# The first layer of a perceiver kernel in half searches tile by tile, with its context made in passes on ScalarE and GpSimd

**Trace summary.** The page is one execution under the profiler, slowest core; times in us unless marked ns, Lnnn a source line. Parts: engine busy times, 40 slices in busy tenths (PEclk is TensorE's granted clock), DMA queues, the critical chain, the costliest instruction groups (busy, mean ns, idle before and its releaser), DMA issues.

```text
span 805.1 us, 19934 instructions
## 1 busy us (share of the span) xinstructions
PE 620.8 (77%) x7375; PEld 267.9 (33%) x7375; DVE 735.7 (91%) x1721; ACT 665.5 (83%) x774; POOL 464.2 (58%) x272
## 2 busy tenths in 40 slices
PE   1576768776877778887878888788878759999598
PEld 0221213454542233332323333233333224444243
DVE  6979999999874799999999999999999999999852
ACT  3898986443569999999999899999999978999711
POOL 3000006160329999999999999999999960000000
PEclk9975678796759999999999899999999999999879
DMA  6343453000423315050432505043150524650001
GB/s 220 119 163 142 148 186 124 2 3 39 172 84 137 144 75 216 3 217 31 191 132 86 218 3 217 30 191 143 75 216 3 217 105 168 238 216 2 27 1 52
DMA packets 20060, 95.80 MB, mean 119 GB/s; under 512 B 7573, under 2 KB 12705, under 8 KB 15882
## 3 DMA queue, kind: packets, MB, share of 16 engines
q1 hardware_dynamic: 19978, 94.59, 30.4%
HBM read 90.13 MB, written 2.88 MB: 116 GB/s over the span
## 4 chain that ended last, share of the span: by engine, by line
DVE 33%; PE 23%; ACT 15%; issue 13%; POOL 10%; DMA 2%; SPq 1%; DVEq 1%; POOLq 0%; ACTq 0%
PE psG L1444 11%; POOL hot L579 10%; DVE idx L684 9%; DVE val L679 8%; ACT hot L1102 8%; DVE left L681 6%; ACT junk L1152 4%; PE psG L1488 4%; PE psK L1216 3%; DVE xnT L858 3%; DVE gst L855 1%; DMA pts_dram<-hot 1%; SPq L348 1%; DVE st L629 1%; ACT spread L983 1%
## 5 line engine op out<-in xcount | busy, mean ns | idle before, releaser
L1444 PE MATMUL psG<-hot,fcur 128*32 128x512 bf16 x6144 | 379.5, 395 | 91.5 <-ACT hot L1102 52.6
L579 POOL TENSOR_SCALAR hot<-spread,stepb 128x2048 uint8<-128x2048 f16 x216 | 421.9, 1977 | 15.2 <-DMA fcur<-feat 15.2
L1102 ACT ACTIVATE hot<-spread,stepb 128x2048 uint8<-128x2048 f16 x200 | 388.4, 1994 | 1.1 <-POOL hot L570 1.1
L1444 PEld LDWEIGHTS psG<-hot,fcur 128*32 128x32 bf16 x6144 | 156.8, 99 | 315.0 <-issue 68.9
L684 DVE FIND_INDEX8 idx<-val,key 128x8 uint32<-128x512 f32 x256 | 170.6, 686 | 0.0
L679 DVE MAX8 val<-left 128x8 f32<-128x512 f32 x192 | 122.7, 681 | 0.0
L858 DVE TENSOR_REDUCE xnT<-psG 128x512 f32 (+1 forms) x128 | 86.9, 679 | 20.2 <-ACT junk L1152 20.1
L681 DVE MATCH_REPLACE8 left<-val,left 128x512 f32<-128x512 f32 x128 | 85.6, 677 | 0.0
L1216 PE MATMUL psK<-pts 4*128 4x512 f32 x128 | 71.6, 682 | 18.1 <-DMA pts<-pts_dram 18.0
L845 DVE TENSOR_SCALAR hot<-spread,pos 128x2048 bf16<-128x2048 f16 x96 | 66.3, 747 | 0.1
L526 POOL COPY spread<-wkv 128x512 f32<-128x512 f32 x1 | 0.6, 609 | 113.1 <-DMA hot<-in_L_attn_Wo 113.1
(11 more groups left out here) (257 smaller groups left out, 565.0 us busy)
## 6 DMA issues: line engine op xcount, KB each, us to landing
spread<-idx_dram SPq DMA_DIRECT2D x16, 4096.0 KB, 11.8
spread<-in_ctx SPq DMA_DIRECT2D x16, 1024.0 KB, 4.8
fcur<-feat SPq DMA_DIRECT2D x16, 96.0 KB, 13.1
x<-in_x SPq DMA_DIRECT2D x1, 1024.0 KB, 5.4
hot<-in_L_attn_Wo SPq DMA_DIRECT2D x1, 1024.0 KB
hot<-in_L_attn_mask SPq DMA_DIRECT2D x1, 1024.0 KB, 5.8
hot<-in_L_attn_weight SPq DMA_DIRECT2D x1, 1024.0 KB, 8.1
key<-max_dram SPq DMA_DIRECT2D x16, 64.0 KB, 2.0
```

The lines of the kernel that those rows point to most:

```text
L579: pool.tensor_scalar(low_bytes(i % 2, m), spread[:, slot, RG * D * i:RG * D * (i + 1)], SAT, stepb[:, m:m + 1], ALU.mult, ALU.add).then_in ...
L1102: act.activation(low_bytes(i % 2, m), spread[:, slot, RG * D * i:RG * D * (i + 1)], ACT.Identity, bias=stepb[:, m:m + 1], scale=SAT).then_ ...
L1444: mm = pe.matmul(psG[F * j:F * j + F, i % 4, :], fcur[:, slot, part, m, :], hot[:, i % 2, m, D * j:D * j + D], start=(part == 0 and m == O ...
```

**Timings so far.**

| | us |
|---|---|
| time, median of 3 runs (805.78 to 807.13) | 806.96 |
| the profiled execution's own time | 807.1 |
| its span, first to last instruction | 805.1 |
| busy: TensorE / VectorE / ScalarE / GpSimd | 620.8 / 735.7 / 665.5 / 464.2 |
| one pass of ScalarE over a context block (lines 983, 987, 992) | 2.08, 1.99, 1.99 |
| one GpSimd pass 128x2048, float16 to uint8 (line 579) | 1.977 |
| one context matmul 128x512 bf16 (lines 1297, 1298), 128 in all | 0.556, 0.551 |
| mean granted TensorE clock, share of full speed | 0.896 |

**Reference program.**

```python
def fake_quant(x, scale, zp):
    q = jnp.clip(jnp.round(x / scale + zp), 0.0, 255.0)
    return (q - zp) * scale
# x (16, 32, 512), ctx_4096 (16, 512, 512)
x = x + fake_quant(layernorm(x)) @ fake_quant(ctx_4096)          # first layer
x = x + latent_attention(layernorm(x))                           # 32 heads
x = x + lora_experts(layernorm(x))                               # top 2 of 4
# neighbours: 32 nearest of 512 points, taken from two rows of the context
xyz = ctx_4096[:, 0:2, :]
idx = top_k(-pairwise_distance(xyz), 32)                         # per batch, per point
g = layernorm(x)[batch, :, idx] @ W.T + b                        # gathered features
x = x + max_over_32(relu(batch_norm(g)))
x = x + layernorm(x) @ block_masked_weight.T
x = x + scale * (excitatory_inhibitory(layernorm(x)) @ kernel)
```

**Change tried.** LAG goes from 4 to 2. In the first layer each tile comes with one half search instead of two, so batches 0 and 1 are searched there and not batches 0 to 3. In the gather stage 14 batches have the form with searches and two the form without. The order of the halves in it is turned: half 1 of batch g+2 and then half 0 of batch g+3. The context is scaled on ScalarE (Relu), clamped and rounded on GpSimd, and centred on ScalarE for even blocks and on GpSimd for odd ones. The quantising of x is spread over ScalarE and VectorE, tile by tile. The transposes of weights and the products of attention weights go between the blocks of tiles 1, 2 and 3; `q1T` has two buffers. Loads and waits on the DMA queue follow this order, and the scalars' loads are issued from ScalarE's queue.

```diff
--- before.py
+++ after.py
...
-LAG = 4
+LAG = 2
...
-HOT_BEFORE = {0: 0, 3: 1, 6: 2, 8: 3}
+SEARCHED = (0, 3, 6, 8, STEPS)
+REST = (LEFT, LEFT + 2, LEFT + 4, LEFT + 6, STEPS)
 MAX_AFTER = 2
 INH_SCALE = float(np.float32(-0.8 / (1.0 - 0.8)))
...
-        q1T = space(11264, 256, BF16).rearrange("p (c n) -> p c n", c=KC)
+        q1T = space(11264, 512, BF16).rearrange("p (a c n) -> p a c n", a=2, c=KC)
...
-            def next_tile(t):
-                load_pts(t + 1)
-                for j in range(JB):
-                    sp.wait_ge(ctx_up, t * JB + j + 1)
+            def next_tile(t, pieces):
+                for j in pieces:
+                    sp.wait_ge(ctx_up[j % 2], t * 2 + j // 2 + 1)
                     load_ctx(t + 1, j)
-            with sp.Fori(0, NT - 2) as t:
-                next_tile(t)
-                store_idx(t)
-            next_tile(NT - 2)
+            load_pts(1)
+            next_tile(0, range(JB))
             chunks = "(c p) n -> p c n"
             load("attn", wq[:, :, :], wq_in.rearrange(chunks, p=P))
...
+            pool.wait_ge(qc_up, 3)
+            def round_ctx(t, j):
+                pool.wait_ge(ctx_scaled, t * JB + (j + 1))
+                pool.tensor_scalar(raw[:, j], raw[:, j], QMAX, ROUND, ALU.min, ALU.add).then_inc(ctx_rounded, 1)
+            def centre_ctx(t, j):
+                pool.wait_ge(ctx_rounded, t * JB + (j + 1))
+                pool.wait_ge(ctx_mm, t * JB + (j + 1))
+                pool.tensor_scalar(q2[:, j % 2], raw[:, j], -1.0, ROUND + QMAX, ALU.mult, ALU.add).then_inc(ctx_up[1], 1)
+            def round_context(t):
+                round_ctx(t, 1)
+                round_ctx(t, 2)
+                centre_ctx(t, 1)
+                round_ctx(t, 3)
+                if t < NT - 1:
+                    round_ctx(t + 1, 0)
+                centre_ctx(t, 3)
+            round_ctx(0, 0)
+            for t in range(NT - 1):
+                round_context(t)
             pool.wait_ge(wt_sb, 3)
             pool.wait_ge(ld["attn"], 16 * (8 + KC))
             pool.tensor_copy(wkvx, wkv[:, :, :].unsqueeze(2).broadcast_to([P, KC, H, DKV]))
             pool.tensor_copy(bvx[:, :, :], bvT[:, :].unsqueeze(2).broadcast_to([P, KC, P]))
             pool.tensor_tensor(wvx[:, :, :, :], wvT[:, :, :].unsqueeze(2).broadcast_to([P, KC, H, DKV]),
                                head16[:, :, :].unsqueeze(3).broadcast_to([P, KC, H, DKV]), ALU.mult).then_inc(wvx_up, 1)
+            round_context(NT - 1)
...
-            layernorm(0)
-            dve.wait_ge(xn_up[0], NT)
-            for t in range(NT):
-                i = dve.tensor_scalar(xn[:, t, :], xn[:, t, :], qc[:, 0:1], sc[:, 1:2], ALU.mult, ALU.add)
-            link(i)
-            for t in range(NT):
-                i = dve.tensor_scalar(xn[:, t, :], xn[:, t, :], 0.0, QMAX, ALU.max, ALU.min)
-            link(i)
-            for t in range(NT):
-                dve.tensor_scalar(q1[:, t, :], xn[:, t, :], ROUND, qc[:, 4:5], ALU.add, ALU.add).then_inc(q1_up, 1)
-            for t in range(NT):
-                dve.wait_ge(q1_up, t + 1)
-                i = dve.tensor_reduce(rowsum[:, t:t + 1], q1[:, t, :], AX.X, ALU.add)
-            link(i)
+            def clamp_and_round(t):
+                dve.wait_ge(q1_scaled, t + 1)
+                dve.tensor_scalar(xn[:, t, :], xn[:, t, :], QMAX, ROUND, ALU.min, ALU.add).then_inc(q1_round, 1)
+            for t in range(NT):
+                stats(0, t)
+            for t in range(NT + 1):
+                if t < NT:
+                    normalise(0, t)
+                if t:
+                    clamp_and_round(t - 1)
+            dve.wait_ge(q1_up, NT)
             link(dve.tensor_scalar(rowterm[:, :], rowsum[:, :], qc[:, 11:12], qc[:, 10:11], ALU.mult, ALU.add))
             def search_step(b, half, k):
...
-            with dve.Fori(0, NT) as t:
-                for half in range(2):
-                    for k in range(STEPS):
-                        search_step(t, half, k)
+            for t in range(NT):
+                for k in range(STEPS):
+                    search_step(t // 2, t % 2, k)
                 dve.wait_ge(ctx_mm, t * JB + (JB + 2))
                 dve.tensor_scalar(u1, psG[:, 1, :], qc[:, 8:9], None, ALU.mult).then_inc(fin1, 1)
...
-            def two_batches(g, last, first_ones=False, turns=False):
+            def two_batches(g, last, first_ones=False, turns=False, ends_here=False):
                 for slot in range(2):
                     dve.wait_ge(idx_ld, (g + slot) * 32 + 32)
                     before = last and not (turns and slot == 0)
                     for i in range(NG):
-                        half, first = i // (NG // 2), i % (NG // 2)
...
                         if last:
                             continue
-                        if first_ones and not slot:
-                            if LEFT + i < STEPS:
-                                first_search(1, LEFT + i, LEFT + i + 1)
+                        if half == 0 and slot and ends_here:
                             continue
-                        at = sorted(HOT_BEFORE)
-                        for k in range(at[first], (at + [STEPS])[first + 1]):
-                            search_step(g + (slot + LAG), half, k)
+                        if first_ones and not slot and half:
+                            first_search(1, REST[first], REST[first + 1])
+                            continue
+                        for k in range(SEARCHED[first], SEARCHED[first + 1]):
+                            search_step(g + (slot + LAG + (1 - half)), half, k)
             two_batches(0, False, True)
-            with dve.Fori(1, LAST // 2) as pair:
+            with dve.Fori(1, LAST // 2 - 1) as pair:
                 two_batches(pair * 2, False)
+            two_batches(LAST - 2, False, ends_here=True)
             two_batches(LAST, True, turns=True)
-            two_batches(LAST + 2, True)
             gather_stats(B - 1, 1, True)
             as_sums(B - 1, B, True)
...
                 act.wait_ge(ld_ctx[j], t * 16 + 16)
                 act.activation(raw[:, j], raw[:, j], ACT.Relu, bias=sc[:, 3:4], scale=qc[:, 1:2]).then_inc(ctx_scaled, 1)
-            def round_ctx(t, j):
-                act.wait_ge(ctx_scaled, t * JB + (j + 1))
-                act.activation(raw[:, j], raw[:, j], ACT.Identity, bias=qc[:, 2:3]).then_inc(ctx_rounded, 1)
             def centre_ctx(t, j):
                 act.wait_ge(ctx_rounded, t * JB + (j + 1))
                 act.wait_ge(ctx_mm, t * JB + (j + 1))
-                act.activation(q2[:, j % 2], raw[:, j], ACT.Relu, bias=qc[:, 3:4], scale=-1.0).then_inc(ctx_up, 1)
+                act.activation(q2[:, j % 2], raw[:, j], ACT.Identity, bias=qc[:, 3:4], scale=-1.0).then_inc(ctx_up[0], 1)
+            for i, a in enumerate((s1_in, z1_in, s2_in, z2_in, es_in)):
+                act.dma_start(sc[:, i:i + 1], a.partition_broadcast(P)).then_inc(ld["scales"], 16)
+            act.wait_ge(ready, 1)
             root(0)
-            act.wait_ge(ready, 1)
             act.preload_act_table(ACT.Relu)
             act.wait_ge(qc_up, 3)
-            scale_ctx(0, 0)
-            round_ctx(0, 0)
-            for i in range(4):
+            def first_keys(i):
                 act.wait_ge(key_ps, i + 1)
                 act.activation(key[:, i, :], psK[:, i % 2, :], ACT.Copy).then_inc(key_sb, 1)
+            def scale_x(t):
+                act.wait_ge(xn_up[0], t + 1)
+                act.activation(xn[:, t, :], xn[:, t, :], ACT.Relu, bias=sc[:, 1:2], scale=qc[:, 0:1]).then_inc(q1_scaled, 1)
+            def centre_x(t):
+                act.wait_ge(q1_round, t + 1)
+                act.activation(q1[:, t, :], xn[:, t, :], ACT.Identity, bias=qc[:, 4:5],
+                               accum_out=rowsum[:, t:t + 1]).then_inc(q1_up, 1)
+            def turned_x(t):
+                act.wait_ge(q1t_ps, t + 1)
+                act.activation(q1T[:, t % 2].rearrange("p c n -> p (c n)"), psM[:, 0:D // 2].bitcast(BF16), ACT.Copy).then_inc(q1t_sb, 1)
+            for t in range(NT + 1):
+                if t < NT:
+                    scale_x(t)
+                if t:
+                    centre_x(t - 1)
+            scale_ctx(0, 0)
             scale_ctx(0, 1)
-            act.wait_ge(wt_ps, 1)
-            act.activation(larT[:, :, :], psI[:, 0:KC * (ER + E)].rearrange("p (c n) -> p c n", c=KC), ACT.Copy).then_inc(wt_sb, 1)
-            act.activation(gwT[:, :], psI[:, KC * (ER + E):KC * (ER + E) + P], ACT.Copy).then_inc(wt_sb, 1)
-            act.activation(wvT[:, :, :], psI[:, D - KC * DKV:D].rearrange("p (c d) -> p c d", c=KC), ACT.Copy).then_inc(wt_sb, 1)
...
-            def first_layer(t, last):
-                act.wait_ge(q1t_ps, t + 1)
-                act.activation(q1T[:, :, :].rearrange("p c n -> p (c n)"), psM[:, 0:D // 2].bitcast(BF16), ACT.Copy).then_inc(q1t_sb, 1)
-                for half in range(2):
-                    for j in ((1, 2, 3), (4,))[half]:
```

(226 more changed lines are left out.)

113 lines of the change are left out of this document (45 added, 68 removed).

**After the run.** Slower: a run takes 5.1% more time than it did.

The changed kernel takes 848.31 us (median of 4 runs, 847.68 to 850.06), the kernel before 807.05 us beside it: ratio 1.0511, 95% interval 1.0481 to 1.054. It is 41 us slower; the prediction had 786 us.

A forecast was written before the change was run, and what follows sets the result against it. VectorE was taken to bound the first layer before, TensorE a tile after, and VectorE, ScalarE and GpSimd to be full in the gather stage: 807 - 44 + 25 = 788 us, said as 786 for TensorE's clock, range 775 to 798.

The forecast's parts named there:

- VectorE sets the pace of the first layer, and half of its searches leave it: First layer: VectorE almost always busy from 25 to 152 us with eight half searches; four stay, 56 us leave its queue.
- GpSimd's six passes a tile cost 2 us each, 12 us in all: First layer, per tile: GpSimd makes six passes, 12 us if each costs the 2 us of its other 2048-element pass.
- The rival: First layer: GpSimd's new float32 passes cost 6.2 us each, layer ends near 171 us, kernel about 851 us; slower, chance 0.09.
- TensorE is the longest of the engines in a tile, and costs VectorE 12 us of new waits: First layer: TensorE needs about 18.5 us a tile, so 12 us are taken off the gain for new waits on it.
- 9 us for the last tile: First layer: the last tile also holds the float32 weight products on TensorE, perhaps 9 us more.
- The first layer ends 44 us earlier: First layer: 56 us leave VectorE's queue, less 12 us for new waits on TensorE; it ends 44 us earlier.
- the quantising of x waits on ScalarE: First layer: the quantising, about 7 us, becomes shorter on VectorE but now waits on ScalarE, counted as nothing.
- The searches come back at 25 us in the gather stage: Gather stage: two batches more in searched form, half batches at 17.6 us in place of 11.3 us, give back 25.2 us.
- this room take up the shifted steps: Gather stage: the free room in VectorE's first batch takes the searches that shifted; no size given.
- TensorE's clock may rise, 2 us: TensorE's clock may rise as it works more densely, so the forecast goes from 788 to 786 us.
- a sum of 788 us: Whole kernel: 807 us, less 44 us in the first layer, plus 25 us in the gather stage.

**Why the prediction was wrong.**

The main cause: GpSimd's clamp and rounding of a context block, a minimum with 255 and an addition, took 7.08 us for 128x2048 elements, where the prediction counted 2 us. With the minimum replaced by a multiplication by 1.0, and nothing else changed, the same pass took 1.90 us and the kernel 795.5 us in place of 848.3 us, 1.4% faster than the kernel before in place of 5.1% slower. That kernel, called the one with the fast pass below, leaves out the upper clamp of the context.

- **VectorE sets the pace of the first layer, and half of its searches leave it.** Right for the kernel before: it was busy 120.4 us of the 127 us from 25 to 152 us. After the change it was busy 66.6 us of the 139 us from 27 to 166 us.
- **GpSimd's six passes a tile cost 2 us each, 12 us in all.** This is the step that failed. Four of the six, the roundings of a tile's four context blocks, take 7.08 us, two 1.90 us: 32.1 us a tile, 128.5 us for four. With a start at 28.9 us, 2.3 us of weight copies and 1.6 us of short gaps that is the 161.3 us at which GpSimd's last pass ends; the layer ends 4.8 us behind it. The estimate came from a pass of the same size (128x2048, float16 to uint8, 1.977 us); size alone doesn't set the price, and that pass has the fast pair of operations, a multiplication and then an addition. A run with another pair in each pass showed this: multiply and add, in either order and also with an addend per partition, took 1.90 to 1.97 us; any pair tried with a minimum, a maximum or a subtraction, and add with add, 7.08 to 7.11 us; one operation alone 5.36 to 5.38 us; and a bf16 result in place of float32 changed nothing.
- **Contention with VectorE is not the reason.** The 16 rounding passes of the changed kernel lie between 7.077 and 7.107 us, whether VectorE searched (the one at 36 us, beside which VectorE was busy throughout) or stood idle (the one at 59.5 us). The Trainium skill says in "SBUF — State Buffer", section "Who interferes with whom", that a VectorE instruction with at most one SBUF input and outside the two-port modes doesn't contend with GpSimd; this trace agrees as far as the searches go, with 7.1 us beside them and 7.1 us without; it shows these times, not the ports that a search uses.
- **What the Trainium skill would have priced.** The Trainium skill, "GPSIMD Engine Reference", section "3.1 Elementwise — side-by-side cycle accounting", says that a body of up to two operations is bound by its ports at 1.03 cycles an element; with the 1.2 GHz that it uses, an estimate from this page is 1.76 us for 2048 elements. The multiply and add pass, 1.90 us, comes near it; minimum and add, also two operations, took 7.08 us, and one operation alone 5.4 us, and there the measurement decides.
- **The rival, new float32 passes as dear per element as GpSimd's older pass that scales a weight (`ek`), 851 us.** It came within 3 us, on a basis that was partly right. That older pass is a multiplication alone, 1.56 us for 512 elements or 6.2 us for 2048; a multiplication alone over a context block took 5.38 us here. The rival charged 6.2 us for all six passes, 37 us a tile; in truth it was 7.08 for four and 1.90 for two. And it put the layer's end at 171 us, where it was 166 us, and the gather stage's growth at 25 us, where it was 20; the 7 us by which the stretch between them grew made up for most of this, so that it came so close is in part luck. It had been given 9 chances in 100: the two rows of GpSimd's `tensor_scalar` at hand, 0.97 and 3.05 ns an element, spoke against each other, and the prediction took the faster without a reason.
- **TensorE is the longest of the engines in a tile, and costs VectorE 12 us of new waits.** Never seen in the changed kernel, where GpSimd held everything up. With the fast pass VectorE stood 17.4 us before its four epilogues (the instructions that close a tile), against 4.9 us in the kernel before, 12.5 us more. The size came out right, the reason only in part: from 31 to 115 us TensorE was busy 67.4 us and VectorE 66.0 us, and TensorE itself stood 15.0 us for blocks that ScalarE centres, some of them behind a context load. The figure was also not the sum of its terms: 32 context matmuls at 0.556 us and 3.8 us of distances are 21.6 us a tile, not 18.5 with transposes; and 18.5 us against VectorE's 16.4 us, with 9 us for the last tile, gives 17.4 us, not 12. So the hit on 12 us is luck in good part.
- **The first layer ends 44 us earlier.** It ended 13.5 us later, and with the fast pass 37.4 us earlier. The rest is the start, which the prediction left out, or counted as nothing where the quantising of x waits on ScalarE: the first search starts at 31.3 us and not at 25.6 us. The scalars were first used at 15.0 us and not at 9.9 us; the last of them, now issued from ScalarE's queue, landed 12.2 us after its issue, where it had taken 6.2 us, though the queue as the reason wasn't isolated. Then VectorE was done with the quantising of x at 27.0 us and stood 4.3 us for the first keys, which ScalarE copies only behind its part of the quantising and two context scalings (4.1 us).
- **The searches come back at 25 us in the gather stage.** The stage grew by 20.2 us, of which about 4 us are a wait of its own: the last batch's load stands behind the store and twelve loads of maxima on the DMA queue, and VectorE and ScalarE stood 3.6 and 4.3 us for it. With that load issued first and the fast pass, the stage was 16.7 us longer than before, against the 25.2 us of the term: the direction was right, the term half too high. The trace shows where the difference lies. The full half searches in the stage went from 22 to 26, and between their starts a half batch took 17.9 us before and 17.8 us after; four of these in place of four at 11.3 us would be 26 us. But two half batches of the searched form carry no full search. Before, both lay ahead of the first full search, which began 34.6 us into the stage. In the changed kernel it began after 14.3 us, with one of the two ahead of it; the other lies behind the last search and has no steps at all, about 12 us. That is an estimate: of the 79.2 us from the last full search's start to the end of the stage, some 18 us are that search, 45 us four half batches at 11.3 us, and about 4 us the wait for the load. The prediction had let this room take up the shifted steps and given it no price.
- **TensorE's clock may rise, 2 us.** In the first layer the granted clock was 0.76 before and 0.77 in the changed kernel, where TensorE was busy 69 of 139 us (90 of 127 before); with the fast pass it was 0.84. Over the whole profiled execution it was 0.896, 0.893 and 0.914. What this was worth in time wasn't isolated.
- **Not in the sum:** the stretch between first layer and gather stage grew by 7.2 us (4.5 us with the fast pass, 8.7 us with all passes on ScalarE). One part can be seen: with the fast pass VectorE waited 3.8 us for the square roots behind the layer, against 0.6 us before. ScalarE came to them only at 118.4 us, 3.3 us behind the layer's end, and first loaded its activation table, 1.28 us; in the kernel before, that load began at 151.7 us, 0.8 us ahead of the layer's end. The rest wasn't isolated.

With the fast pass the kernel took 795.5 us against a sum of 788 us, inside the range of 775 to 798 us, with errors that partly cancel: the layer gained 37 us and not 44, the stretch behind it lost 4.5 us that weren't counted, and the gather stage, still with its late load, lost 21 us and not 25. With all three passes on ScalarE, where they had been, it took 822.5 us. So in these runs the move of searches paid only where GpSimd made its passes in 2 us, and that was measured without the upper clamp; a pass that clamps and is as fast wasn't tried.

**What to carry to other kernels.**

A pass moved to GpSimd has to be priced by its own operations, not only by the size of a pass that the engine already makes: find a row with the same pair, and if there is none, hold the price as open and give the dear case its due chance. Where two rows of one instruction differ threefold per element, the difference is the question to settle before any sum. When work is moved off an engine that was full, look at what the freed time is handed to: here VectorE lost 56 us of searches and stood 67.9 us waiting for products whose inputs GpSimd made.

**What the runs showed of the hardware.**

GpSimd's `tensor_scalar` over 128x2048 float32 elements has three prices in these runs: 1.90 us for a multiplication and an addition in either order (1.97 us with the addend per partition), 5.4 us for a single operation, 7.1 us for any other pair tried. One operation is dearer than two of the right kind: a multiplication alone took 5.38 us, a multiplication by 1.0 and an addition 1.90 us. So a pass with an addition alone can be written as multiply by 1.0 and add.
